# Second loop of a graph kernel: scaling in the PSUM bank, and one reduction for the dot

### Which function is being tuned?

```python
h = gelu(edge_scalar_attr @ W_mlp1 / sqrt(8));  h = gelu(h @ W_mlp2 / sqrt(64))
w00, w01, w10, w11 = h @ Wp_00, h @ Wp_01, h @ Wp_10, h @ Wp_11      # 32 wide each
e0, e1 = feat0[edge_src], feat1[edge_src]                           # gathered rows: 32, and 32 x 3
out0_a = w00 * e0 * ea0
out0_b = w11 * sum(e1 * ea1, -1)                                    # the dot of three components
out1_a = (w01 * e0)[:, :, None] * ea1[:, None, :]
out1_b = w10[:, :, None] * e1 * ea0[:, :, None]
n0, n1 = segment_sum([out0_a, out0_b], edge_dst), segment_sum([out1_a, out1_b], edge_dst)
```

### What was edited?

ScalarE writes the scaled weights back to the columns of the PSUM bank that it read, and no longer waits for the values of two steps ago on its own. Three of VectorE's products then take their weights from that bank, the product of the third weight with e0 is written there too and read from there, and the two adds of three components become one reduction. The wait for the scaled weights stands ahead of all products of a step.

```diff
-        scaled = tile("scaled", [P, 2, TG, 2 * MUL])
-        dot = tile("dot", [P, 2, TG, MUL])
-        scal = tile("scal", [P, TG, MUL])
+        dot = tile("dot", [P, TG, MUL])
-        PRODUCTS = 5
+        PRODUCTS = 4
@@ ScalarE
-                    at_least(act, vals_ready, g.back(2).uses())
                     for t in range(TG):
-                        nc.scalar.activation(scaled[:, g.slot(2), t, :], w_ps[:, g.slot(2), t, 0:2 * MUL], ACT.Copy,
+                        scaled = w_ps[:, g.slot(2), t, 0:2 * MUL]
+                        nc.scalar.activation(scaled, scaled, ACT.Copy,
@@ VectorE
                         to, w = vals[:, s, :, :], w_ps[:, s, :, :]
+                        scal = w[:, :, 2 * MUL:3 * MUL]
                         at_least(dve, vals_ready, g.back(1).uses())
+                        dve.wait_ge(scaled_ready, g.uses(1, TG))
                         dve.wait_ge(rows_gathered[g.slot(NX)], g.uses(NX, 16 * TG))
                         nc.vector.tensor_tensor(dots[:, :, :, :], e1, a1, ALU.mult).then_inc(products, 1)
-                        dve.wait_ge(scaled_ready, g.uses(1, TG))
-                        nc.vector.tensor_tensor(scal[:, :, :], w[:, :, 2 * MUL:3 * MUL], e0, ALU.mult).then_inc(products, 1)
+                        nc.vector.tensor_tensor(scal, scal, e0, ALU.mult).then_inc(products, 1)
+                        nc.vector.tensor_tensor(to[:, :, 0:MUL], w[:, :, 0:MUL], e0, ALU.mult)
                         dve.wait_ge(products, g.index(PRODUCTS, 1))
-                        nc.vector.tensor_tensor(dot[:, 0, :, :], dots[:, :, 0, :], dots[:, :, 1, :], ALU.add).then_inc(products, 1)
-                        nc.vector.tensor_tensor(to[:, :, 0:MUL], scaled[:, s, :, 0:MUL], e0, ALU.mult)
+                        nc.vector.reduce_sum(dot[:, :, :], dots[:, :, :, :].rearrange("p t c w -> p t w c"), mybir.AxisListType.X).then_inc(products, 1)
+                        nc.vector.tensor_tensor(to[:, :, MUL:D].rearrange("p t (c w) -> p t c w", c=3), e1, bc(w[:, :, MUL:2 * MUL], 2, 3), ALU.mult)
+                        dve.wait_ge(products, g.index(PRODUCTS, 2))
+                        nc.vector.tensor_tensor(to[:, :, D:D + V3].rearrange("p t (c w) -> p t c w", c=3), bc(scal, 2, 3), a1, ALU.mult).then_inc(products, 1)
                         dve.wait_ge(products, g.index(PRODUCTS, 3))
-                        nc.vector.tensor_tensor(dot[:, 1, :, :], dot[:, 0, :, :], dots[:, :, 2, :], ALU.add).then_inc(products, 1)
-                        nc.vector.tensor_tensor(to[:, :, MUL:D].rearrange("p t (c w) -> p t c w", c=3), e1, bc(scaled[:, s, :, MUL:2 * MUL], 2, 3), ALU.mult)
-                        nc.vector.tensor_tensor(to[:, :, D:D + V3].rearrange("p t (c w) -> p t c w", c=3), bc(scal[:, :, :], 2, 3), a1, ALU.mult).then_inc(products, 1)
-                        dve.wait_ge(products, g.index(PRODUCTS, 4))
-                        nc.vector.tensor_tensor(to[:, :, D + V3:DX], dot[:, 1, :, :], w[:, :, 3 * MUL:4 * MUL], ALU.mult).then_inc(vals_ready, 1)
+                        nc.vector.tensor_tensor(to[:, :, D + V3:DX], dot[:, :, :], w[:, :, 3 * MUL:4 * MUL], ALU.mult).then_inc(vals_ready, 1)
```

### What did one profiled run look like?

One profiled execution on the slowest core, in us unless ns is written; L12 is line 12 of the kernel. 1 busy time (PEld: TensorE's weight loads), 2 busy tenths in 40 slices (PEclk: granted clock), 3 DMA queues, 4 the chain that ended last, 5 costly groups with the idle time before them and its releaser, 6 DMA issues. The chain is left out here.

```text
span 5678.0 us, 64148 instructions
## 1 busy us (share of the span) xinstructions
PE 3800.4 (67%) x14998; PEld 2562.9 (45%) x14998; DVE 3234.7 (57%) x10180; ACT 1796.4 (32%) x5061; POOL 3325.5 (59%) x3251
## 2 busy tenths in 40 slices
PE   2566666666666666666657585777866766677677
PEld 2243444444444444444435364554644544455455
DVE  3344554555555545554457485566765765566666
ACT  1243444444444344444442121222222222222222
POOL 3455555555555555555527676566766676757654
PEclk6778888888888888888878787788977887778778
DMA  4433333333333333333311111111111111111111
GB/s 150 123 107 97 110 109 105 109 106 103 107 108 110 105 108 107 102 105 104 104 46 43 43 42 44 42 42 42 43 43 44 41 43 45 44 41 46 39 41 52
DMA packets 327847, 432.36 MB, mean 76 GB/s; under 512 B 132339, under 2 KB 217543, under 8 KB 327336
## 3 DMA queue, kind: packets, MB, share of 16 engines
q1 hardware_dynamic: 224008, 216.62, 13.4%
q0 software_dynamic: 103168, 211.49, 13.2%
q10 hardware_dynamic: 288, 0.04, 0.0%
HBM read 411.20 MB, written 16.65 MB: 75 GB/s over the span
## 5 line engine op out<-in xcount | busy, mean ns | idle before, releaser
L228 POOL DMA_INDIRECT ahead_rows<-feat,ahead_idx x1612 | 1765.7, 1095 | 916.8 <-issue 498.4
L185 POOL DMA_INDIRECT ring_rows<-xl,ring_idx x1612 | 1534.1, 952 | 1286.1 <-DVE attn_msg L1101 722.8
L941 PE MATMUL attn_sums_ps<-attn_msg,attn_onehot 128*128 128x136 f32 x3224 | 555.5, 326 | 845.8 <-DVE c_acc_attn L1042 483.1
L1597 PE MATMUL conv_sums_ps<-conv_vals,conv_onehot 128*128 128x256 f32 x3224 | 934.5, 438 | 101.7 <-issue 59.2
L1635 ACT ACTIVATE conv_scaled<-conv_w_ps,c_xT 128x64 f32<-128x64 f32 x1612 | 373.5, 314 | 1817.0 <-remote 891.9
L1604 PE MATMUL conv_w_ps<-c_Wp,conv_hid 128*128 128x256 f32 x1612 | 512.3, 448 | 626.8 <-ACT conv_hid L1641 381.6
L941 PEld LDWEIGHTS attn_sums_ps<-attn_msg,attn_onehot 128*128 128x128 f32 x3224 | 487.9, 225 | 894.8 <-issue 887.5
L1597 PEld LDWEIGHTS conv_sums_ps<-conv_vals,conv_onehot 128*128 128x128 f32 x3224 | 659.5, 215 | 343.9 <-issue 180.3
L1107 DVE SCALAR_TENSOR_TENSOR attn_leaky<-attn_pre_ps,c_b_r,attn_fifth 128x512 f32<-128x512 f32 x403 | 301.5, 748 | 807.9 <-ACT attn_fifth L990 612.4
L990 ACT ACTIVATE attn_fifth<-attn_pre_ps,c_b_r 128x512 f32<-128x512 f32 x403 | 274.8, 682 | 1439.0 <-remote 898.4
L1660 DVE TENSOR_SCALAR conv_onehot<-c_iota,c_dst_pos 128x128 f32<-128x128 f32 x1612 | 359.4, 299 | 603.0 <-remote 395.7
(11 more groups left out here) (221 smaller groups left out, 4709.5 us busy)
## 6 DMA issues: line engine op xcount, KB each, us to landing
c_xT<-in_attrT SPq DMA_DIRECT2D x403, 256.0 KB
attn_rel<-rel_group SPq DMA_DIRECT2D x403, 126.0 KB
ring_rows<-xl,ring_idx POOLq DMA_INDIRECT x1612
ahead_rows<-feat,ahead_idx POOLq DMA_INDIRECT x1612
attn_xr_win<-xr_parts SPq DMA_DIRECT2D x403, 31.5 KB
ahead_radial<-in_radial_halves SPq DMA_DIRECT2D x101, 64.0 KB
attn_limit<-limit SPq DMA_DIRECT2D x403, 16.0 KB
xr_parts<-set_parts SPq DMA_DIRECT2D x13, 384.0 KB
```

The costliest lines, as they stand in the source:

```text
L185: pool.indirect_dma_start(self.rows[:, b, t, :], None, self.q["xl"][:, :], bass.IndirectOffsetOnAxis(ap=self.idx[:, s.slot(2), j * TG + t: ...
L228: pool.indirect_dma_start(self.rows[:, k.slot(U), t, :], None, self.q["feat"][:, :], bass.IndirectOffsetOnAxis(ap=self.idx[:, bass.ds(k.in ...
L941: last = nc.tensor.matmul(to, onehot[:, g.slot(2), t, :], msg[:, g.slot(2), t, :, :].rearrange("p h o -> p (h o)"), start=wins > 1 or t == ...
L1597: last = nc.tensor.matmul(to, onehot[:, g.slot(2), t, :], vals[:, g.slot(2), t, :], start=wins > 1 or t == 0, stop=wins > 1 or t == TG - 1)
```

### How fast was the old version?

| what | value |
|---|---|
| time, median of 3 | 5671.08 us |
| profiled execution: own time, span | 5679.73 us, 5678.0 us |
| busy over the span: PE, DVE, ACT, POOL | 67%, 57%, 32%, 59% |
| gathers of the second loop (L228, POOL), x1612 | 1765.7 us busy, mean 1095 ns; idle before them 916.8 us, of it "issue" 498.4 us |
| a gather while VectorE is idle (at 4246.88 us) | 0.94 us, and 0.30 us of issue before it |
| granted clock, 3600 to 4600 us, in tables of 500 us | 0.83, 0.78 |
| DVE products L1691 and L1692 in a stretch without waits | start at 4200.93 and 4201.13 us |
| DVE L1660, idle before it in the loop | 603.0 us, of it "remote" 395.7 us |
| longest waits inside a stall at 4242 to 4272 us | ACT 23.68 us ("remote"), PE 24.75 us ("issue") |

### What happened to the run time?

Change in run time: +0.98%.

The changed kernel takes 5728.06 us (median of 14 runs, 5697.29 to 5778.51), the kernel before 5674.56 us over the 14 runs beside it (5642.39 to 5712.6): a ratio of 1.0098, 95% interval 1.0067 to 1.013. It is 1% slower, where 0.4% faster was forecast. The profiled execution of the changed kernel is one of its quickest (5695.55 us, 16 us above that of before), so the traces show less than the medians do.

The account below looks back on a forecast made before the run. The prediction saw no engine filling the second loop, with VectorE the pace of its bursts and unexplained stalls between. Its terms, 30 + 12 - 12 - 10 = 20 us faster, gave 5651 us, 8 times in 10 between 5580 and 5700 us.

Parts of the forecast that it names:

- Held-up gathers: Second loop, GpSimd: gathers held by VectorE's two-SBUF products drop from 1.095 to 0.94 us, about 250 us of busy time.
- Little of it is on the path ... I count 30 us gained: Second loop: freed gathers save only VectorE's 30 us of waiting for gathered rows; GpSimd waits 398 us for VectorE.
- the stalls of up to 24 us: Second loop, between bursts: TensorE, ScalarE and VectorE each stand up to 24 us for nothing recorded, possibly fetching code.
- The reduction: VectorE, each step: one reduction of 0.46 us replaces two adds of 0.20 us; +0.06 us x 403 at half weight, 12 us lost.
- The moved wait: VectorE's first product now stands behind ScalarE's wait, waited out 75 times: at most 35 us lost, 10 counted.
- Fewer instructions: Each step has one VectorE instruction and one ScalarE wait less; if stalls are code fetches, some 12 us gained.
- The way to a slower kernel: Reduction or PSUM products cost 0.1 us more each step, moved wait counts fully: 5,715 us; slower by over 0.5% had 0.20.
- The way to a larger gain: Second loop: the stalls depend on gathers held up in bursts, so up to 90 us go; no chance of its own given.

### Why was the prediction wrong?

It said 5651 us, 0.4% faster; the measured time was 5728 us, 1.0% slower. The main cause of the loss is one operand. In the changed kernel the last wide product of a step, of the third weight with the edge attributes, reads PSUM instead of a second SBUF tensor. With that operand alone changed in the kernel before, the whole loss was there: 5693 us against 5638 us, a ratio of 1.0098 (1.0073 to 1.0123), and gathers fell from 1097 to 968 ns. With three of four gathers left out, all of the changed kernel's operands in PSUM added nothing to its loop beyond the reduction's 33 us. So the loss arises with the gathers, and it shows as late signals of TensorE. That it comes because the gathers run more freely is the likeliest reading, argued and not shown.

**Held-up gathers, right.** It said that gathers are held by VectorE's products of two SBUF tensors and that about 250 us of GpSimd's busy time would go. A gather that took 2.42 us in a burst took 0.94 to 1.27 after, the mean fell from 1095 to 962 ns, and 215 us went. The Trainium skill, page "SBUF — State Buffer", section "SBUF: two separate sides", has the rule: a VectorE operation with two SBUF inputs and a GpSimd operation that reads SBUF exclude each other for the whole instruction. The trace agrees as far as it goes: 2.42 us against 0.94, and GpSimd's 215 us.

**"Little of it is on the path ... I count 30 us gained", the step that failed.** The prediction counted what freed gathers give back only by VectorE's waits for gathered rows, 30 us, gave them no cost, and took the stalls of up to 24 us as given or as fetches of the code. What the runs showed in its place is a loss of 55 us with one operand changed, and gathers that cost the loop far more than is waited for them. With three of four gathers left out and the other engines' work unchanged, the loop went from 2673 to 1693 us and the stalls with it: ScalarE's waits with no recorded releaser went from 892 to 16 us. TensorE's recorded signals, up to 44 us behind the modelled ends of its matmuls with all gathers, came on time but for two or three. With two gathers a step the loop took 1695 us, the same. Nor were the stalls fetches: of 61 instruction packets of queue 8, 13 fell into the 65 steps of over 9 us, fewer than the 24 of their share of the time. As many packets came with one gather a step, and took as long each (1.02 us on average, 1.05 before), yet a single step was over 9 us long.

In steps without waits the kernel before had let 2.25 gathers pass (2.83 after), and TensorE signalled on time for up to 13 such steps in a row; after, no such row is longer than 4. The collision that the change removed looks like a brake that kept the gathers to a pace which TensorE bore. It can't be the whole account: with the reduction alone and with the scaling in the bank alone 2.85 and 2.89 gathers passed, the rows were 5 steps long, and nothing was lost.

**The reduction, too small a step, and no effect seen.** It said +0.06 us a step at half weight, 12 us. It was +0.10 us (0.50 us instead of two times 0.20), and alone it cost nothing that is resolved: 1.0004 (0.9982 to 1.0027), an interval that leaves room for 12 us but not for 40. VectorE does not set the pace of the loop while all gathers run. Only with the gathers cut does that pace count: there the changed kernel's loop took 33 us more, 402 steps of 0.084 us.

**The moved wait, 10 us.** The wait for the scaled weights ahead of all products was to cost 10 us. Put back alone in the changed kernel it left 1.0092 (1.0065 to 1.0119), against 1.0098: not resolved, and small.

**Fewer instructions, 12 us gained.** Nothing of it is seen. It rested on the stalls being fetches, which they are not.

**The rivals that it named.** The way to a slower kernel gave 5715 us by VectorE's longer step and the early wait. The size was near by luck, the reasons were not: with the two adds put back in the changed kernel the ratio stayed at 1.0114. The way to a larger gain, up to 90 us, was that the stalls depend on gathers held up in bursts. The stalls do depend on the gathers, but not in that sense: they went when gathers were left out, and the 1% was lost where gathers were held up least.

**What stays open.** Why TensorE signals late when gathers run more densely was not found. No run separates the writing of descriptors by GpSimd, the transfers and their semaphore updates from one another; the last packets of a gather end about 1.2 us after the gather's instruction in both kernels. The traces hold a lead. In the kernel before, 44 of ScalarE's 75 waits of over 6 us for the weights ended when GpSimd had started nothing for more than 1.5 us after its last gather, mostly 2 to 3 us, though GpSimd stands still so long for only 12% of the loop. With the one operand changed it was 67 of 117, at 17% of the time, in the changed kernel 44 of 106, at 16%. So late signals often come when the gathers pause. That would fit gathers that hold the signals up, but a long stall also fills the ring and so makes the pause.

Nor is the loss proportional to the freedom of the gathers. Means of 1009 and 982 ns, in the kernels with the reduction alone and with the in-place scaling alone, cost nothing, and 968 ns cost all of it. What sorts all kernels is whether the last wide product of a step reads two SBUF tensors (1.000, three kernels) or not (1.008 to 1.011, five kernels). The gathers differ in one place: one that starts 1.6 to 2.0 us into a step without waits, beside the last wide product, took 1.38 us on average in the kernel before, 1.34 and 1.18 us in the two that lost nothing, and 0.95 us in all five that lost. That the operand acts only through the gathers is argued from the changed kernel with one gather a step, where the operands in PSUM cost nothing beyond the reduction's 33 us. A direct effect of that PSUM read on TensorE which also needs the gathers is not excluded.

### What carries over to other kernels?

Idle time that ends in "remote", on an engine that waits for TensorE, is a question and not a constant: compare the recorded semaphore updates with the modelled ends of the matmuls, and leave out each neighbour's work in turn to see which one makes the stalls go. A low wait for a transfer doesn't show that the transfer is free. Before a brake on a background engine is removed, ask what its slower pace may have protected; here two gathers a step cost nothing, four cost 980 us of a loop of 2673, so the number of gathers a step is worth far more than VectorE's operands. Whether pacing four of them would help was not tried.

### What did the runs show of the hardware?

TensorE's semaphore updates came up to 44 us after the modelled end of its matmuls in the kernel before, and then several close together (4223.26, 4223.30 and 4223.40 us in a stall of the changed kernel), while VectorE's and ScalarE's nearly always came after 0.01 us. This was there with four gathers by GpSimd in each step (185 updates less than 0.1 us behind another) and all but absent with one or two (5 each).

The granted clock went with TensorE's gaps: 0.79 in the loop of the kernel before, 0.97 and 0.98 with one and two gathers a step, where TensorE had no long gaps. The Trainium skill, page "SBUF — State Buffer", section "SBUF: two separate sides", says that DMA and compute operations cannot slow each other at SBUF. These runs do not contradict that for the port, but the loop as a whole was 980 us slower with all four gathers a step than with one, at a DMA share of 0.15.

An operation of VectorE whose result goes to PSUM (128x128 elements, 293 ns) or whose input lies there (384 wide, 545 to 552 ns) took as long as one on SBUF alone (287 to 291 ns, 557 ns).
